# Preparing the edges between the steps of the sweep, and the crossing column inside the loops

### What does this kernel compute?

```python
def _sage_conv(x, src, dst, Wl, bl, Wr, num_nodes):
    agg = jax.ops.segment_sum(x[src], dst, num_segments=num_nodes)
    cnt = jax.ops.segment_sum(jnp.ones((src.shape[0],), x.dtype), dst, num_segments=num_nodes)
    mean = agg / jnp.maximum(cnt, 1.0)[:, None]
    out = mean @ Wl.T + bl + x @ Wr.T
    norm = jnp.linalg.norm(out, axis=-1, keepdims=True)
    return out / jnp.maximum(norm, EPS)
...
h = _sage_conv(x, src, dst, W1l, b1l, W1r, n)
h = jax.nn.relu(h)
h = _sage_conv(h, src, dst, W2l, b2l, W2r, n)
...
x = _layernorm(x + h)
```

### Which lines change?

The block of preparation is gone, and so is the trip of the bias through DRAM. The sweep's block begins at once; its first product waits for the summed first weight and for six small transfers of the bias. The first five iterations (30 steps) of the sweep are written out, and each DVE step is followed by one piece of the preparation (n = 0 to 28); PE's one product of it stands behind step 26. The count of blocks is read by every engine after those 30 steps; the passes, the fetch of the records and the columns follow five iterations later than before. GpSimd makes the constants and fills the unused rows of `h_all` with transfers of 128 rows instead of SyncE's 1,024. The first layer's crossing column is worked inside the last iteration of the sweep, the second layer's between the last pairs of columns. The stores of blocks that don't fit beside the sweep move to ACT's queue; with 28 blocks none is left over.

Core of the diff (the arithmetic of pieces 3 to 27 is that of the old block):

```diff
+EARLY = 5
+SPREAD = 26
...
-        with ExitStack() as first:
-            prepare_edges(nc, first, locals())
         with ExitStack() as second:
             columns = column_buffers(nc, second, locals())
             col_sems = column_sems(sem, sems)
             with ExitStack() as sweep:
+                edges = edge_buffers(nc, sweep, locals())
...
-            sp.wait_ge(nb_known, 1)
...
-                    sp.dma_start(v["h_all"][bass.ds(at, P * CB), :].rearrange("(p r) d -> p (r d)", p=P),
-                                 zeros[:]).then_inc(filled, 16)
-                    alone_wait(sp, filled, 16 * i + 16, v["mark"])
-            sp.wait_ge(record_out, 16)
-            sp.wait_ge(ramp_out, 16)
...
-            dve.wait_ge(weights_in, 16 * 6)
-            for n in "12":
-                ve.tensor_tensor(W[f"w{n}s_sb"][:], W[f"w{n}l_sb"][:], W[f"w{n}r_sb"][:], ALU.add)
-            for t in range(2):
-                then(ve.tensor_copy(bpart[:, t, :], bias[:]))
-                then(ve.tensor_tensor(bias[:], bias[:], bpart[:, t, :], ALU.subtract))
-            ve.tensor_copy(bpart[:, 2, :], bias[:]).then_inc(bias_ready, 1)
...
+    def store_columns(eng, i, j, columns=2):
+        for n in range(columns):
+            q = CB - 1 - j - n
+            rows = P * CB * i + P * (1 + q) if columns == 2 else 0
+            eng.wait_ge(s["drained"], CB * i + CB - 1 - q + 3)
+            eng.dma_start(h_all[bass.ds(HID0 + rows, P), :], b["col_out"][:, q, :]).then_inc(s["stored"][q], 16)
     def counts(eng):
+        eng.wait_ge(nb_known, 1)
         nb = eng.value_load(v["nb_i"][0:1, 0:1], min_val=1, max_val=MAXB)
-        n1 = eng.value_load(v["nb_i"][0:1, 5:6], min_val=0, max_val=TRI - 5) + 1
+        n1 = eng.value_load(v["nb_i"][0:1, 5:6], min_val=0, max_val=TRI - 6 - EARLY) + 1
         np = eng.value_load(v["nb_i"][0:1, 6:7], min_val=0, max_val=-(-MAXB // PASSES) - 1) + 1
...
-    def loops(eng, step, finale=None, passes=None, between=None, block_end=None, alone=None):
+    def loops(eng, step, finale=None, prepare=None, passes=None, between=None, block_end=None, alone=None):
+        for i in range(EARLY):
+            for k in range(PAIRS):
+                step(i, k, early=i == 0)
+                if prepare:
+                    prepare(PAIRS * i + k)
         nb, n1, np = counts(eng)
-        def with_passes(i, early):
+        with eng.Fori(0, np) as i:
             for k in range(PAIRS):
-                step(i, k, early=early)
+                step(i + EARLY, k)
                 if passes:
                     passes(i, k)
-        with_passes(0, True)
-        with eng.If(np > 1):
-            with eng.Fori(0, np - 1) as i:
-                with_passes(i + 1, False)
+        np = np + EARLY
         for k in range(PAIRS):
             step(np, k)
             if between:
...
             with eng.Fori(0, n1 - 1) as i:
                 with_columns(np + 2 + i, i + 1, i)
         with_columns(np + 1 + n1, None, n1 - 1)
-        with eng.Fori(np + 2 + n1, TRI) as i:
+        with eng.Fori(np + 2 + n1, TRI - 1) as i:
             for k in range(PAIRS):
                 step(i, k)
-        step(TRI, 0)
...
+        for k in range(PAIRS):
+            step(TRI - 1, k, total=nb)
+        step(TRI, 0)
+        if finale:
+            finale()
         return nb
...
+            load_xT(0)
+            sp.wait_ge(blank, 2)
+            for tile, t, lead, width in ((di, dst, 1, EPR + 3), (si, src, 0, EPR + 1)):
+                sp.dma_start(tile[0:1, lead:width],
+                             bass.AP(t.tensor, 0, [[EPR, 1], [1, width - lead]])).then_inc(edges_in, 16)
+                sp.dma_start(tile[1:P - 1, :], bass.AP(t.tensor, EPR - lead, [[EPR, P - 2], [1, width]])).then_inc(edges_in, 16)
+                sp.dma_start(tile[P - 1:P, 0:LAST + lead],
+                             bass.AP(t.tensor, EPR * (P - 1) - lead, [[EPR, 1], [1, LAST + lead]])).then_inc(edges_in, 16)
+            for t in range(1, SLOTS):
+                load_xT(t)
...
+            nc.gpsimd.memset(di[:], -1).then_inc(blank, 1)
+            nc.gpsimd.memset(si[:], -1).then_inc(blank, 1)
+            nc.gpsimd.memset(ones3[:], 0.0).then_inc(ones_zeroed, 1)
+            nc.gpsimd.memset(ident[:], 0.0).then_inc(ident_zeroed, 1)
+            nc.gpsimd.memset(bias3[:], 0.0).then_inc(bias_zeroed, 1)
+            pool.wait_ge(ones_zeroed, 1)
+            nc.gpsimd.memset(ones3[0:3, :], 1.0).then_inc(ones_ready, 1)
+            pool.wait_ge(ident_zeroed, 1)
+            nc.gpsimd.affine_select(out=ident[:], in_=ident[:], compare_op=ALU.not_equal, fill=1.0, base=0,
+                                    pattern=[[-1, P]], channel_multiplier=1).then_inc(ident_made, 1)
+            nc.gpsimd.memset(onesf[:], 1.0)
...
+            nc.gpsimd.iota(ramp[:], pattern=[[1, N // RP]], base=0, channel_multiplier=N // RP).then_inc(ramp_made, 1)
+            nc.gpsimd.memset(v["hrow"][:], 0).then_inc(hrow_zeroed, 1)
+            nc.gpsimd.memset(zeros[:], 0.0).then_inc(zeroed, 1)
+            pool.wait_ge(counted, 1)
+            nc.gpsimd.partition_all_reduce(cmax[:], cnt[:], P, bass.bass_isa.ReduceOp.max).then_inc(max_known, 1)
+            pool.wait_ge(f_ready, 1)
+            pool.wait_ge(numbered, 1)
+            alone_wait(pool, ramp_out, 16, v["mark"])
+            nc.gpsimd.indirect_dma_start(redirect, bass.IndirectOffsetOnAxis(v["f_put"][:, 0:1], 0), f_num[:], None,
+                                         bounds_check=N - 1, oob_is_err=False).then_inc(f_put_out, 16)
+            pool.wait_ge(f_put_out, 16)
+            pool.wait_ge(hrow_zeroed, 1)
             nb = counts(pool)[0]
+            end = pool.value_load(v["nb_i"][0:1, 2:3], min_val=FEWB, max_val=MAXB)
+            alone_wait(pool, zeroed, 1, v["mark"])
+            with pool.If(nb < end):
+                with pool.Fori(0, end - nb) as i:
+                    for q in range(CB):
...
+                        pool.dma_start(h_all[bass.ds(at, P), :], zeros[:]).then_inc(filled, 16)
+                    alone_wait(pool, filled, 16 * CB * i + 16 * CB, v["mark"])
+            alone_wait(pool, record_out, 16, v["mark"])
...
+            pe.wait_ge(ones_ready, 1)
+            pe.wait_ge(w1_ready, 1)
+            pe.wait_ge(bias_in, 16 * 6)
...
+                if total is not None and k == CARRY:
+                    carry_over(pe, total, s, b, v, nc, 0)
+                if total is not None and k == CARRY + 3:
+                    col["transposes"](pe, total, 0)
+                if total is not None and k == CARRY + 4:
+                    col["products"](pe, total, 0)
...
+            def prepare(n):
+                if n == SPREAD:
+                    pe.wait_ge(diag_ready, 1)
+                    te.matmul(spread, onesf[:], diag[:], start=True, stop=True).then_inc(spread_ready, 1)
...
+            act.dma_start(W["w1l_sb"][:], v["w1l"].rearrange("(h k) n -> k h n", k=P)).then_inc(w1_read, 16)
+            act.dma_start(W["w1r_sb"][:], v["w1r"].rearrange("(h k) n -> k h n", k=P)).then_inc(w1_read, 16)
+            act.dma_start(bias[0:1, 0:D], v["b1"].rearrange("(o d) -> o d", o=1)).then_inc(bias_read, 16)
+            act.dma_start(bias[0:1, D:2 * D], v["b2"].rearrange("(o d) -> o d", o=1)).then_inc(bias_read, 16)
+            act.dma_start(W["w2l_sb"][:], v["w2l"].rearrange("(h k) n -> k h n", k=P)).then_inc(w2_read, 16)
+            act.dma_start(W["w2r_sb"][:], v["w2r"].rearrange("(h k) n -> k h n", k=P)).then_inc(w2_read, 16)
+            act.wait_ge(bias_zeroed, 1)
+            act.wait_ge(bias_ready, 1)
+            for part in range(3):
+                for r in range(2):
+                    act.dma_start(bias3[part:part + 1, :, r, :],
+                                  bpart[0:1, part, :].rearrange("o (l n) -> o l n", l=2)).then_inc(bias_in, 16)
...
+                if total is not None and k == CARRY + 2:
+                    col["mean"](act, total, 0)
+                    store_own(total, 0, 1)
+                if total is not None and k == CARRY + 4:
+                    col["copy_transposed"](act, total, 0)
+                if total is not None and k == CARRY + 5:
+                    finish(total, 0, 1)
...
+            dve.wait_ge(w1_read, 32)
+            ve.tensor_tensor(W["w1s_sb"][:], W["w1l_sb"][:], W["w1r_sb"][:], ALU.add).then_inc(w1_ready, 1)
+            dve.wait_ge(bias_read, 32)
+            for part in range(2):
+                then(ve.tensor_copy(bpart[:, part, :], bias[:]))
+                then(ve.tensor_tensor(bias[:], bias[:], bpart[:, part, :], ALU.subtract))
+            ve.tensor_copy(bpart[:, 2, :], bias[:]).then_inc(bias_ready, 1)
+            dve.wait_ge(w2_read, 32)
+            ve.tensor_tensor(W["w2s_sb"][:], W["w2l_sb"][:], W["w2r_sb"][:], ALU.add).then_inc(w2_ready, 1)
+            nb_e = [None]
+            def prepare(n):
+                if n == 0:
+                    then(ve.memset(v["order"][:], 0.0))
+                if n == 1:
```

(152 more changed lines are left out.)

154 lines of the change are left out of this document (72 added, 82 removed).

### What does the profiler show before the change?

How to read it: one execution, slowest core, us unless ns; L and a number is a source line. 1 busy time by engine, 2 the same in 40 slices (tenths; PEclk the granted TensorE clock), 3 DMA queues, 4 the chain that set the end, 5 groups by cost and what they waited for, 6 DMA issues and landing times. The chain is left out here.

```text
span 2982.2 us, 66333 instructions
## 1 busy us (share of the span) xinstructions
PE 2774.8 (93%) x14458; PEld 2335.7 (78%) x14458; DVE 2337.7 (78%) x9172; ACT 2175.8 (73%) x8065; POOL 1598.5 (54%) x1654
## 2 busy tenths in 40 slices
PE   0999989999999999999999999999999698888886
PEld 0777768888888888888888888888888577777775
DVE  5799967777777777777777777777777699899986
ACT  0676757777777778777777777777777477777775
POOL 1000067777777777777766554543000277777775
PEclk9999999999999999999999999999999799999998
DMA  3566666777777777777777677767777456666663
GB/s 134 201 225 215 216 206 216 240 239 243 234 248 236 239 236 236 236 236 241 239 239 225 239 243 242 247 238 243 248 237 244 144 160 183 189 191 189 190 190 119
DMA packets 309503, 649.79 MB, mean 218 GB/s; under 512 B 63915, under 2 KB 180491, under 8 KB 308824
## 3 DMA queue, kind: packets, MB, share of 16 engines
q1 hardware_dynamic: 211056, 506.86, 49.1%
q0 software_dynamic: 64896, 111.94, 14.6%
q10 hardware_dynamic: 33512, 30.57, 3.0%
HBM read 354.98 MB, written 300.99 MB: 220 GB/s over the span
## 5 line engine op out<-in xcount | busy, mean ns | idle before, releaser
L763 POOL DMA_INDIRECT got<-edge_records,e_idx x232 | 232.1, 1000 | 398.5 <-DVE e_idx L993 328.3
L1258 POOL DMA_INDIRECT gathered<-h_all,get_idx x224 | 225.3, 1006 | 361.4 <-DVE get_idx L1427 292.7
L821 PE MATMUL ps_z1a<-w1s_sb,xT_tile 128*128 128x256 f32 x1568 | 371.8, 380 | 0.0
L821 PE MATMUL ps_z2a<-w2s_sb,hT 128*128 128x256 f32 x1568 | 370.4, 379 | 0.0
L821 PE MATMUL ps_z2b<-w2s_sb,hT 128*128 128x256 f32 x1560 | 369.6, 380 | 0.0
L821 PE MATMUL ps_z1b<-w1s_sb,xT_tile 128*128 128x256 f32 x1560 | 369.4, 380 | 0.0
L821 PEld LDWEIGHTS ps_z2a<-w2s_sb,hT 128*128 128x128 f32 x1568 | 298.2, 190 | 55.3
L821 PEld LDWEIGHTS ps_z2b<-w2s_sb,hT 128*128 128x128 f32 x1560 | 297.6, 191 | 55.3
L514 ACT ACTIVATE col_junk<-ps_col 128x256 bf16<-128x256 f32 x450 | 168.5, 380 | 233.0 <-PE ps_col L505 228.7
L821 PEld LDWEIGHTS ps_z1a<-w1s_sb,xT_tile 128*128 128x128 f32 x1568 | 299.1, 191 | 38.1
L821 PEld LDWEIGHTS ps_z1b<-w1s_sb,xT_tile 128*128 128x128 f32 x1560 | 297.1, 190 | 37.9
(11 more groups left out here) (176 smaller groups left out, 7028.9 us busy)
## 6 DMA issues: line engine op xcount, KB each, us to landing
xT_tile<-xT SPq DMA_DIRECT2D x195, 512.0 KB, 5.0
x_tile<-x SPq DMA_DIRECT2D x195, 512.0 KB
h_all<-h_tile SPq DMA_DIRECT2D x195, 512.0 KB
out<-o_tile SPq DMA_DIRECT2D x195, 512.0 KB, 3.0
self_x<-own ACTq DMA_DIRECT2D x225, 128.0 KB
h_all<-col_out SPq DMA_DIRECT2D x225, 128.0 KB
own<-h_all SPq DMA_DIRECT2D x225, 128.0 KB
x_own<-self_x SPq DMA_DIRECT2D x225, 128.0 KB
```

Source lines behind the costliest of these rows:

```text
L763: nc.gpsimd.indirect_dma_start(got[:, q, :], None, v["recs"], bass.IndirectOffsetOnAxis(v["e_idx"][:, q:q + 1], 0)).then_inc(rec_got, 16)
L821: last = te.matmul(z[:, r, :], aT[:, r, h, :], w[:, h, :], start=False, stop=(r == 1 and h == H - 1))
L1258: nc.gpsimd.indirect_dma_start(b["gathered"][:, q, 0:D], None, table, bass.IndirectOffsetOnAxis(get_idx[j // HB][:, q % HB:q % HB + 1], 0) ...
```

### What were the times without the change?

| | |
|---|---|
| timed, median of 3 runs | 2981.43 us |
| the profiled execution's own time | 2984.32 us |
| its span in the trace | 2982.2 us |
| PE busy | 2774.8 us (93%) |
| DVE busy | 2337.7 us (78%) |
| ACT busy | 2175.8 us (73%) |
| POOL busy | 1598.5 us (54%) |
| PE busy from 0 to 50 us | 0.80 us |
| DVE busy from 0 to 50 us | 33.75 us |
| PE busy from 1000 to 2250 us | 1250.00 us |
| mean granted clock of PE | 0.988 |

### What happened to the run time?

The kernel now needs 1.4% less time.

The changed kernel takes 2938.68 us (median of 4 runs, 2936.1 to 2941.19) against 2980.81 us of the kernel before beside it (4 runs, 2977.36 to 2986.87): the ratio is 0.9857, with a 95% interval of 0.9842 to 0.9872. That is 42 us less.

What follows compares the result with a forecast made beforehand. The prediction took PE to bound the sweep. Its terms summed as 2981.4 - 61 (earlier start) + 17 (slower steps) - 6.5 - 6 (the two ends) = 2925 us, with a range of 2911 to 2944 us.

Steps and rivals of the forecast that it cites:

- The side: Whole kernel: faster by over 0.2%, chance 0.96; within 0.2% had 0.01, slower by over 0.2% had 0.03.
- the main mechanism: In the sweep, limited by PE: an earlier start is gained one for one, less what moved work adds to the steps.
- The start: Start of the sweep: PE's first product at about 15 us, so 61 us gained.
- The 30 steps with pieces: First 30 sweep steps: 4.8 us each instead of 4.3, about 15 us lost, plus 2 us for longer pieces.
- The passes stay as they are: Sweep after the 30 steps: passes, fetch of first records and columns unchanged, only later; no cost in the sum.
- The ends: Crossing columns: about 6.5 us gained at the sweep's end and about 6 us in the second layer.
- The other side: In the 30 steps: DVE stalls make them 7 us, all-engine waits add; about 2990 us, slower side's chance 0.03.

### Why the prediction came out as it did

The forecast was 2925 us, faster, within 2911 to 2944; the kernel took 2938.7 us. The side and the main mechanism were right, one step of the sum was wrong, and the gain was 42 us where 56 were forecast.

**Main cause.** The kernel is faster because its sweep, which PE bounds, begins earlier. The first product stands at 17.67 us instead of 75.73, 58.1 us earlier, and some 25 of these were given back later. With all pieces of the preparation put ahead of the first step, but in the same block and with the other removals kept, the first product stood at 48.17 us and the kernel took 2949.0 us, 10.3 more than the change and 31.7 less than the kernel before. With the crossing columns put back at the ends it took 2948.2 us, so these carry 9.5 of the 42 us. If the parts add up, about 22 us come from what went with the old block: the end of the block, the fill of zeros ahead of the sweep and the trip of the bias through DRAM. In the kernel before 20.6 us lay between DVE's last operation of the preparation and the first product. These three were not separated.

**The start: right, a little oversized.** An estimate of 15 us for the first product, or 61 us gained, was set against 17.67 and 58.1. The six small transfers of the bias, issued from 9.55 us on, held the first product until 17.67 us.

**The 30 steps with pieces: half the forecast cost.** They were taken to run at the 4.8 us of a step with passes, plus something for the long pieces, 17 us in all. From the first of these steps to the last, 29 intervals, they took 132.8 us; with the pieces ahead of the sweep they took 125.4 us. The cost is 7.4 us. The first 13 steps ran at 4.3 us, although nearly all of them carried pieces. Meanwhile DVE fell behind: its first reciprocal `q` in a step came 0.26 us behind PE's transposes in step 3 (counted from 0) and 2.39 us behind them in step 12. The kernel before shows the same in its steps with passes: the first ten ran at 4.3 us, with `q` slipping from 0.19 us in step 3 to 2.68 us in step 9, and only the later ones at 4.8. DVE's slack is spent first, and a window from the middle of the passes doesn't show it.

**"The passes stay as they are": this step failed.** The forecast moved them to a later time and gave the join between the written-out steps and the loops no price in its sum. It cost 17.1 us, more than the whole miss of 13.7. PE waited 3.57 us where all engines read the counts and then ran eight products in 3.32 us; later it waited 9.07 us for a load of `xT` and then ran eight products in 3.62 us. Without a wait before them they take 1.89 us. The load stood in SyncE's queue behind the 3.0 MB of records, which the kernel before stored while the sweep had not begun. With that store in ACT's queue the wait fell to 0.72 and 1.32 us and the 11 steps behind the 30th took 58.7 instead of 65.3 us, though the kernel's median fell only to 2935.6 us; with the fill of zeros held back until the store had landed the wait was still 6.24 us and the kernel took 2939.2 us. With the counts read twice the kernel took 2943.6 us, 4.9 more, and PE's wait grew by 1.89 us; so the three readings account for about half of its 3.57 us, and the rest is not explained. With the store moved, the fill held back and two of three readings moved behind the passes, it took 2931.5 us, 7.2 less than the change.

**The ends: right in kind, a little oversized.** 12.5 us were forecast, 9.5 measured with the crossing columns put back. The profiled executions show where: the second layer begins 6.5 us sooner behind the sweep's last store, its last scatter comes 6.2 us sooner behind the one before, and the sweep's last six steps, which now carry the first crossing column, took 27.6 instead of 25.4 us, which gives 2.2 back. So the second layer's 6 us came as forecast, and the sweep's end gave 4.3 where 6.5 were forecast.

**The other side.** Steps of 7 us and a stop of all engines were named as the way to about 2990 us. No step with a piece took more than 5.4 us. The stop came, but it was one of a few us and not of tens.

**What the range owes to luck.** Against the forecast, the start gave 2.9 us less, the join cost 17.1 more and the ends gave 3.0 less, while the steps with pieces cost 9.5 us less. Had these cost the 17 us forecast, the kernel would have come to about 2948 us by this sum, outside the range. The terms as measured, the first three from the profiled executions and the last from medians, are -58.1 + 7.5 + 17.1 - 9.5 = -43 us, against -42.1 of the medians.

### What carries over to other kernels?

Work laid under a bound engine is cheap as long as its helper has slack, and the slack of the first steps is worth more than an average over later ones shows. Here an earlier start by 30.5 us cost 7.4 us in the steps; but the join behind them took 8.8 us more than with the pieces in front, and 10.3 us were left in the kernel's time. So price the seams too: a large store that used to run alone now stands in the queue ahead of the loads that feed the bound engine, and each count that is read into registers stops every engine that reads it. Moving such a reading only moves its stop. And look at what stands between the helper's last operation and the first product: some 22 us of this gain needed no piece under the sweep.

### What did the runs show of the hardware?

- Three more register readings on PE lengthened its wait from 3.57 to 5.46 us, 0.63 us each. The 11 steps around them grew by 3.2 us and the kernel's time by 4.9 us.
- A store of 3.0 MB ahead in the same queue made PE wait 9.07 us for a load of 0.5 MB; from another engine's queue, at the same place of the program, the waits were 0.72 and 1.32 us.
- After the wait of 9.07 us, in which the matmul engine did nothing, eight products took 3.62 us instead of 1.89; the granted clock from 196 to 200 us was 0.50, the lower of its two levels (1.2 and 2.4 GHz). After the wait of 3.57 us they took 3.32 us, and the clock from 162.4 to 166 us was 0.57. After waits of 1.32 and 1.79 us in other runs they took 1.89 us. The kernel's first eight products took 3.62 us too, where the profile lists a clock of 1.00 (18 to 22 us).

```profile
162.40:166.00 3.60, 3.58 (x10) 2.73 (x11) 2.40 (x10) 1.42 (x4) 0.00 (x0) 0.57 0.58 192
196.00:200.00 4.00, 4.00 (x11) 2.96 (x10) 0.00 (x0) 0.29 (x2) 3.08 (x6) 0.50 1.02 415
```

- GpSimd sat for 11.04 us with no releaser that the profile shows before its first select of `ident`, which came at 14.99 us; in the kernel before it sat for 11.42 us before its first iota. The first line is from the kernel after, the second from the kernel before.

```profile
14.99 0.28 POOL L587 TENSOR_SCALAR_AFFINE_SELECT ident<-ident 128x128 f32<-128x128 f32 x1 [11.04 <-issue]
...
13.92 1.17 POOL L249 IOTA ramp<- 80x1250 int32 x1 [11.42 <-issue]
```
